# Deeper buffers in the prologue and other PSUM banks in the attention of a four-layer hybrid kernel

**Profile.** The page is one execution under the profiler, slowest core; times in us unless marked ns, Lnnn a source line. Parts: engine busy times, 40 slices in busy tenths (PEclk is TensorE's granted clock), DMA queues, the critical chain, the costliest instruction groups (busy, mean ns, idle before and its releaser), DMA issues.

```text
span 9358.2 us, 85279 instructions; the slowest of 8 cores (9294.8 to 9358.2 us)
## 1 busy us (share of the span) xinstructions
PE 4957.7 (53%) x21232; PEld 2040.4 (22%) x21232; DVE 3305.1 (35%) x6508; ACT 2357.8 (25%) x3568; POOL 148.5 (2%) x234
## 2 busy tenths in 40 slices
PE   0226646566465564244516556555666666644555
PEld 0213223232232322011202112111111121211222
DVE  0444444444545444355513322332211111014444
ACT  0113132131221312100011101124554665740111
POOL 2000000000000000000020000000000000000000
PEclk9556657567576575566757767666777787876766
DMA  6431101011011010200052222110000000002111
GB/s 96 101 97 42 56 7 62 31 31 62 1 62 44 19 62 10 54 36 36 36 88 72 76 71 69 53 46 28 23 32 32 4 29 32 1 19 54 39 41 39
DMA packets 336298, 419.97 MB, mean 45 GB/s; under 512 B 120993, under 2 KB 181026, under 8 KB 335778
## 3 DMA queue, kind: packets, MB, share of 16 engines
q1 hardware_dynamic: 247314, 360.00, 12.1%
q0 software_dynamic: 88528, 54.52, 3.7%
HBM read 331.39 MB, written 119.87 MB: 48 GB/s over the span
## 4 chain that ended last, share of the span: by engine, by line
PE 35%; DVE 24%; ACT 17%; DMA 11%; issue 10%; DVEq 1%; SPq 1%; POOL 1%; ACTq 1%; POOLq 0%
ACT pt_sb L191 11%; PE pEF L191 10%; PE pCD L191 8%; PE pB L191 8%; PE pA L191 7%; ACT D L191 3%; DVE y L191 2%; DVE t1b L191 2%; DMA wtmp<-win_l 2%; DVEq L189 1%; DMA xtm<-x 1%; ACT tr L191 1%; DMA wq_sb<-wqkv_l 1%; DVE xn L191 1%; PE pT L191 1%
## 5 line engine op out<-in xcount | busy, mean ns | idle before, releaser
L191 ACT ACTIVATE pt_sb<-pEF,ebias 128x1024 bf16<-128x1024 f32 (+1 forms) x640 | 631.9, 987 | 961.1 <-PE pEF L191 900.7
L191 PE MATMUL pA<-pt_sb,vb 128*65 128x512 bf16 (+3 forms) x1152 | 468.5, 407 | 353.5 <-ACT pt_sb L191 276.6
L191 DVE TENSOR_TENSOR pt_sb<-pt_sb,mask01b 128x128 bf16<-128x128 bf16 x512 | 115.2, 225 | 1528.2 <-ACT pt_sb L191 1503.3
L191 ACT ACTIVATE pt_sb<-pCD,ebias 128x1024 bf16<-128x1024 f32 (+2 forms) x640 | 611.3, 955 | 112.3 <-PE pCD L191 29.4
L191 PE MATMUL pB<-pt_sb,vb 128*65 128x512 bf16 (+3 forms) x1152 | 467.5, 406 | 35.2 <-DVE pt_sb L191 29.4
L191 PE MATMUL pA<-r_t,wr_sb 128*128 128x512 bf16 x512 | 146.9, 439 | 633.2 <-DVE h L191 633.2
L191 PE MATMUL pEF<-qq_sb,K_sb 64*128 64x512 bf16 (+1 forms) x1152 | 271.1, 429 | 254.4 <-DVE den_t L191 189.5
L191 ACT ACTIVATE D<-pEF,cumcT 128x128 f32<-128x128 f32 x512 | 188.7, 369 | 851.4 <-PE pCD L191 814.8
L191 DVE TENSOR_TENSOR Gm<-E,Gmsk 128x1024 bf16<-128x1024 f32 x128 | 156.8, 1225 | 557.5 <-ACT E L191 557.5
L191 PE MATMUL pA<-xn,wq_sb 128*128 128x512 bf16 x768 | 226.5, 448 | 222.8 <-DMA wq_sb<-wqkvb_h 121.3
L191 ACT ACTIVATE sig_t<-pA 128x512 bf16<-128x512 f32 x64 | 38.2, 597 | 1135.5 <-PE pA L191 1135.4
(11 more groups left out here) (246 smaller groups left out, 8490.3 us busy)
## 6 DMA issues: line engine op xcount, KB each, us to landing
winm<-winb_h SPq DMA_DIRECT2D x272, 256.0 KB, 2.6
wq_sb<-wqkvb_h SPq DMA_DIRECT2D x192, 256.0 KB, 2.6
xrtB<-xres SPq DMA_DIRECT2D x16, 2048.0 KB, 8.6
xrtC<-xres SPq DMA_DIRECT2D x16, 2048.0 KB, 10.0
xtm<-x SPq DMA_DIRECT2D x32, 512.0 KB, 4.3
xres<-xcs SPq DMA_DIRECT2D x32, 512.0 KB, 3.0
xrt<-xres SPq DMA_DIRECT2D x8, 2048.0 KB, 10.5
xres<-xrt SPq DMA_DIRECT2D x8, 2048.0 KB, 6.9
```

Source lines behind the costliest of these rows:

```text
L191: ins = getattr(h, ent[1])(*ent[2], **ent[3])
```

**Old kernel.**

| what | value |
|---|---|
| time, median of 2 runs | 9354.8 us (9331.53 to 9378.07) |
| the profiled execution's own time | 9359.71 us |
| its span in the profile, slowest core | 9358.2 us |
| the other cores' spans | 9294.8 to 9345.8 us |
| TensorE matmul busy | 4957.7 us (53%) |
| VectorE busy | 3305.1 us (35%) |
| ScalarE busy | 2357.8 us (25%) |
| mean DMA rate | 45 GB/s |

**Computes.**

```python
x = x + mamba2(layernorm(x))      # in_proj, conv of 4 taps, silu, state scan, gate, norm, out_proj
x = x + rwkv_ffn(layernorm(x))
x = x + attention(layernorm(x))   # below
x = x + rwkv_ffn(layernorm(x))

# attention: 16 heads of 64, rope on q and k
att = einsum('bhqd,bhkd->bhqk', q, k) / sqrt(64)
att = where(causal, att, -inf)
y = einsum('bhqk,bhkd->bhqd', softmax(att), v)
out = y @ w_proj + b_proj
```

**Change tried.** In the prologue the buffers xtm, xnt, xcs, xns and stat go from two to four, and the PSUM banks alternate from tile to tile (A, B with E, F; T1 with T2; C with D). In the attention the query tile gets a second buffer, the exponentials a third slot, and the wait for banks A and B goes from the first scores of a head pair to its first value matmuls. Normalization, projection and the sums use banks A and B in place of C to F. The reciprocals stand as 128x64 in place of 16x512. The bfloat16 copies for the sums share memory with yraw.

```diff
-    xtm = ...("xtm", [128, 2 * DM], F32)
+    xtm = ...("xtm", [128, 4 * DM], F32)
...
-        b = j % 2
+        b = j % 4
...
-        if j >= 2:
-            w = [w_tdone[j - 2], w_xnapply[j - 2]]
+        if j >= 4:
+            w = [w_tdone[j - 4], w_xnapply[j - 4]]
...
+        bka, bkb = ("A", "B") if j % 2 == 0 else ("E", "F")
+        bkt1 = "T1" if j % 2 == 0 else "T2"
+        bkc = "C" if j % 2 == 0 else "D"
...
-    qq_sb = al("qq_sb", [128, NCH * 512], BF16)
-    pt_sb = al("pt_sb", [128, 4 * 512], BF16)
+    qq_sb = al("qq_sb", [128, 2 * NCH * 512], BF16)
+    pt_sb = al("pt_sb", [128, 6 * 512], BF16)
...
-    den16 = al("den16", [16, 512], F32)
+    den16 = al("den16", [128, 64], F32)
...
-    xb_t = al("xb_tC", [128, 2 * 512], BF16)
-    x2b = al("x2bC", [128, 2 * 512], BF16)
+    xb_t = yraw[:, 0:2 * 512]
+    x2b = yraw[:, 2 * 512:4 * 512]
...
-        w = [st_q] + (w_c1done if qm == 0 else [w_lastS])
-        ld_qq = S.dma("sync", qq_sb, tile_view(c.q_hbm, qlo, MEGA), waits=w, ch="c2q")
+        qsl = qq_sb[:, (qm % 2) * NCH * 512:(qm % 2 + 1) * NCH * 512]
+        w = [st_q] + (w_c1done if qm == 0 else []) + \
+            ([w_q_used[qm - 2]] if qm >= 2 else [])
+        ld_qq = S.dma("sync", qsl, tile_view(c.q_hbm, qlo, MEGA), waits=w, ch="c2q")
...
-                    s0 = 2 * (kt % 2)
+                    s0 = 2 * (kt % 3)
...
                         if kt <= 1:
-                            w += bgw(c, "AB"[half]) + [ld_qq]
+                            w += [ld_qq]
...
-                        if (kt % 2, half) in w_pv_slot:
-                            wl.append(w_pv_slot[(kt % 2, half)])
+                        if (kt % 3, half) in w_pv_slot:
+                            wl.append(w_pv_slot[(kt % 3, half)])
...
+                        wpv = [w_exp.pop((pkt, half))]
+                        if pkt == 0:
+                            wpv += bgw(c, bky)
                         S.op("tensor", "matmul", pb[bky][0:65, off:512],
                              vb[:, pkt * 1040 + h * 65:pkt * 1040 + h * 65 + 65],
                              psl, start=(pkt == 0), stop=(pkt == nkt - 1),
-                             skip_group_check=True, waits=[w_exp.pop((pkt, half))])
+                             skip_group_check=True, waits=wpv)
...
-            S.op("tensor", "matmul", pb["C"][0:64, 0:512], c.onesrb[0:1, 0:64],
+            S.op("tensor", "matmul", pb[rbk][0:64, 0:512], c.onesrb[0:1, 0:64],
...
-            bk = ("E", "F", "C", "D")[mo % 4]
+            bk = "AB"[mo % 2]
...
+            if cc == 0:
+                w.append(w_wp_used[qm * NCH + NCH - 1])
...
-            S.op("tensor", "matmul", pb["C"][0:1, 0:512], c.onescb, xsl2,
+            S.op("tensor", "matmul", pb["A"][0:1, 0:512], c.onescb, xsl2,
```

More of the change, by code:

```diff
@@ L398, in phase0 @@
     a_sb = st0.enter_context(nc.sbuf_tensor("a_sb", [32, T], F32)).ap()
-    xtm = st0.enter_context(nc.sbuf_tensor("xtm", [128, 2 * DM], F32)).ap()
+    xtm = st0.enter_context(nc.sbuf_tensor("xtm", [128, 4 * DM], F32)).ap()
     x2t = st0.enter_context(nc.sbuf_tensor("x2t", [128, DM], F32)).ap()
[L401 to L404, removed]
+    xnt = st0.enter_context(nc.sbuf_tensor("xnt0", [128, 4 * DM], BF16)).ap()
+    xcs = st0.enter_context(nc.sbuf_tensor("xcs", [128, 4 * DM], F32)).ap()
+    xns = st0.enter_context(nc.sbuf_tensor("xns", [128, 4 * DM], BF16)).ap()
+    statb = st0.enter_context(nc.sbuf_tensor("stat", [128, 32], F32)).ap()
     w_xstore = {}
@@ L441, in phase0 @@
         w_xnapply[j] = S.ms("vector")
+        bka, bkb = ("A", "B") if j % 2 == 0 else ("E", "F")
+        bkt1 = "T1" if j % 2 == 0 else "T2"
+        bkc = "C" if j % 2 == 0 else "D"
         for cc in range(NCH):
-            bk = "A" if cc < 4 else "B"
+            bk = bka if cc < 4 else bkb
             w = (bgw(c, bk) + [ld]) if cc % 4 == 0 else []
@@ L448, in phase0 @@
                 w_tp = S.ms("tensor")
-                w2 = [w_tp] + ([w_xstore[j - 2]] if (j >= 2 and cc == 3) else [])
+                w2 = [w_tp] + ([w_xstore[j - 4]] if (j >= 4 and cc == 3) else [])
                 S.op("scalar", "copy", xc_s[:, (cc - 3) * 128:(cc + 1) * 128],
@@ L454, in phase0 @@
         for cc in range(NCH):
-            w = bgw(c, "T1") + [w_xnapply[j]] if cc == 0 else []
+            w = bgw(c, bkt1) + [w_xnapply[j]] if cc == 0 else []
             if j == 0 and cc == 0:
                 w.append(w_g)
-            S.op("tensor", "transpose", pb["T1"][:, cc * 128:(cc + 1) * 128],
+            S.op("tensor", "transpose", pb[bkt1][:, cc * 128:(cc + 1) * 128],
                  xn_t[:, cc * 128:(cc + 1) * 128], c.idb, waits=w)
@@ L461, in phase0 @@
         w2 = [w_tp]
[L462 to L465, removed]
+        if j >= 4:
+            w2 += [w_nstore[j - 4], w_xnsdone[j - 4]]
+        S.op("vector", "tensor_copy", xn_s, pb[bkt1][:, 0:1024], waits=w2)
+        bgs(c, bkt1, S.ms("vector"))
         w_xns = S.now("vector")
-        w = [w_wdt, w_xns] + bgw(c, "C")
+        w = [w_wdt, w_xns] + bgw(c, bkc)
         for kc in range(NCH):
-            S.op("tensor", "matmul", pb["C"][0:32, 0:128],
+            S.op("tensor", "matmul", pb[bkc][0:32, 0:128],
                  c.wdt_sb[:, kc * 128:kc * 128 + 32], xn_s[:, kc * 128:(kc + 1) * 128],
@@ L475, in phase0 @@
         S.op("vector", "tensor_copy", dtr_sb[:, j * 128:(j + 1) * 128],
-             pb["C"][0:32, 0:128], waits=[w_mm])
-        bgs(c, "C", S.ms("vector"))
+             pb[bkc][0:32, 0:128], waits=[w_mm])
+        bgs(c, bkc, S.ms("vector"))
         w_xstore[j] = S.dma("sync",
@@ L1409, in phaseC @@
     st1.close()
-    qq_sb = al("qq_sb", [128, NCH * 512], BF16)
-    pt_sb = al("pt_sb", [128, 4 * 512], BF16)
+    qq_sb = al("qq_sb", [128, 2 * NCH * 512], BF16)
+    pt_sb = al("pt_sb", [128, 6 * 512], BF16)
     yraw = al("yraw", [128, NCH * 512], BF16)
-    o_t = al("o_tC", [128, 2 * 512], F32)
     den_t = al("den_t", [1, 2 * 512], F32)
-    den16 = al("den16", [16, 512], F32)
+    den16 = al("den16", [128, 64], F32)
     denb_t = al("denb_t", [1, 2 * 512], BF16)
-    xb_t = al("xb_tC", [128, 2 * 512], BF16)
-    x2b = al("x2bC", [128, 2 * 512], BF16)
+    xb_t = yraw[:, 0:2 * 512]
+    x2b = yraw[:, 2 * 512:4 * 512]
     denb_h = c.denb_h
@@ L1430, in phaseC @@
     w_wp_used = {}
+    w_q_used = {}
     for qm in range(NMEGA):
         qlo = qm * MEGA
-        w = [st_q] + (w_c1done if qm == 0 else [w_lastS])
-        ld_qq = S.dma("sync", qq_sb, tile_view(c.q_hbm, qlo, MEGA), waits=w, ch="c2q")
+        qsl = qq_sb[:, (qm % 2) * NCH * 512:(qm % 2 + 1) * NCH * 512]
+        w = [st_q] + (w_c1done if qm == 0 else []) + \
+            ([w_q_used[qm - 2]] if qm >= 2 else [])
+        ld_qq = S.dma("sync", qsl, tile_view(c.q_hbm, qlo, MEGA), waits=w, ch="c2q")
         w = ([w_xrt2] if w_xrt2 else [w_xrt_done]) + ([st_x] if st_x else [])
@@ L1445, in phaseC @@
                     N = 512 - off
-                    s0 = 2 * (kt % 2)
+                    s0 = 2 * (kt % 3)
                     pair = "EF" if kt % 2 == 0 else "CD"
                     for half in range(2):
-                        bks = ("E", "F", "C", "D")[s0 + half]
+                        bks = ("E", "F", "C", "D")[2 * (kt % 2) + half]
                         rows = slice(half * 64, half * 64 + 64)
@@ L1454, in phaseC @@
                         if kt <= 1:
-                            w += bgw(c, "AB"[half]) + [ld_qq]
+                            w += [ld_qq]
                         S.op("tensor", "matmul", pb[bks][:, 0:N],
                              K_sb[rows, cc * T + kt * 128:cc * T + (kt + 1) * 128],
-                             qq_sb[rows, cc * 512 + off:(cc + 1) * 512],
+                             qsl[rows, cc * 512 + off:(cc + 1) * 512],
                              start=True, stop=True,
@@ L1500, in phaseC @@
                              psl, start=(pkt == 0), stop=(pkt == nkt - 1),
-                             skip_group_check=True, waits=[w_exp.pop((pkt, half))])
-                        w_pv_slot[(pkt % 2, half)] = S.ms("tensor")
-            w_pvA = w_pv_slot.get(((nkt - 1) % 2, 0))
-            w_pvB = w_pv_slot.get(((nkt - 1) % 2, 1))
+                             skip_group_check=True, waits=wpv)
+                        w_pv_slot[(pkt % 3, half)] = S.ms("tensor")
+            w_pvA = w_pv_slot.get(((nkt - 1) % 3, 0))
+            w_pvB = w_pv_slot.get(((nkt - 1) % 3, 1))
             w_lastS = w_pvB
@@ L1544, in phaseC @@
                           c.denb_h[0:1, (2 * cc + 1) * 512:(2 * cc + 2) * 512], ch="cdn")
-            w = bgw(c, "C") + [ldb, w_ldb]
-            S.op("tensor", "matmul", pb["C"][0:64, 0:512], c.onesrb[0:1, 0:64],
+            rbk = "AB"[cc % 2]
+            w = bgw(c, rbk) + [ldb, w_ldb]
+            S.op("tensor", "matmul", pb[rbk][0:64, 0:512], c.onesrb[0:1, 0:64],
                  denb_t[0:1, 0:512], start=True, stop=True, waits=w)
-            S.op("tensor", "matmul", pb["C"][64:128, 0:512], c.onesrb[0:1, 0:64],
```

(22 more changed lines are left out.)

**Predicted.** Waits on the chain, chiefly between attention head pairs, were taken to cost the time: 127 us there plus 23 us of reciprocals gave 150 us, 9205 us; with 10 us counted for TensorE's clock, 9195 us, range 9125 to 9270.

**Outcome.** The kernel now needs 1.9% less time.

The changed kernel takes 9196.5 us in the median of 11 runs (9164.5 to 9225.3), the kernel before, timed beside it, 9373.2 us in the median of 10. The ratio is 0.9808, 95% interval 0.9783 to 0.9833: faster by about 180 us (157 to 203), with 2% inside the interval, against a forecast of 9195 us.

The account below looks back on a forecast made before the run.

Parts of the forecast that it names:

- 56 boundaries times 2.27 us: Attention, between head pairs: scores and exponential run under the 2.97 us of copies, 2.27 us less each time, 127 us.
- TensorE's clock: Attention, after head-pair gaps: a shorter gap may keep the clock up, at most 56 us in all, 10 counted.
- The reciprocals: Attention, once per query tile: 3.35 us on 16 partitions becomes an estimated 0.45 us on 128, 23 us in all.
- What should bring nothing: Deeper prologue buffers, second query buffer, third slot of exponentials, projection on two banks: no gain from any.
- the deeper buffers: Prologue: each tile's 4.60 us input wait stays, its load issued behind the previous tile's stores; no gain.
- way to a slower kernel: Attention's steady part: work in the gap costs clock, 1152 steps at 1.53 not 1.26 us, +311 us; slower by over 2% 0.04.

**Why the prediction was right.**

**The main cause.** Between two head pairs the first scores of the next pair no longer wait until VectorE has copied out both value accumulators; only the first value matmul does. In the kernel before TensorE waited 189.5 us for those copies on core 7, in 56 waits; the view of the tile den_t, the denominators, before the change:

```profile
who waited for it (us, times):
  PE pEF L191: 189.5, 56
```

With that one wait moved and nothing else, the attention's stretch from its first to its last denominator fell from 2291.9 to 2166.8 us, 125.1 us, and the time to 0.984 of before (0.9791 to 0.9889). With the whole change but this wait put back, the time was 0.9983 of before (0.9949 to 1.0017). The forecast was 56 boundaries times 2.27 us = 127 us, read from one boundary as the distance from the end of the copies to the first value matmul, less a short issue time. The measured 125.1 us are 2.23 us a boundary; in the walks over head pairs alone, without the stages between query tiles, it is 1590.8 - 1461.6 = 129.2 us, 2.31 a boundary. The mechanism came out because the boundary has one chain: the copies took 2.97 us in both kernels, scores and exponential about 2 us, and when the second was put under the first, the longer remained. After the change the first value matmul starts 0.14 us after the last copy, so the copies are what bounds the boundary now. That the size came out so near is in part luck: the first value matmul came forward by 2.38 us in the median boundary, more than forecast, and TensorE's clock took some of it back (below).

**The reciprocals.** The forecast was a fall from 3.35 to an estimated 0.45 us, once in each of eight query tiles, 23 us. They take 0.55 us, and the layout of 128x64 in place of 16x512 alone shortened the stretch, which holds seven of them, by 17.6 us. The direction and the size hold. In these rows VectorE's time follows the elements of a partition, not the number of partitions: 64 elements on 128 partitions took 0.55 us, 512 on 16 took 3.34 us, and the copies of 512 elements took 0.69 us on one partition and on 64 alike. The Trainium skill's page "VectorE: DVE Perf Modes" (section "Why `tensor_reduce` can't reduce along partition axis") says that each of the 128 partition lanes is an independent pipeline; the trace agrees, with the numbers just given.

**What should bring nothing.** The forecast gave nothing to the rest of the change. In the attention this held to within what can be measured: the moved wait and the reciprocals' layout together, in the kernel before, have a stretch of 2146.3 us, the whole change 2146.1 us. The third slot of exponentials, the second query buffer and the projection on two banks are not seen in it. The query load still makes TensorE wait 64.0 us in eight waits on core 7, where it was 64.9 us: it is issued behind the stores that end the query tile, and a second buffer does not move it ahead of them.

In the prologue the forecast gave nothing to the deeper buffers because each input load is issued behind the previous tile's stores, on one in-order queue. That reason held. With four buffers the third input load still goes out after the second tile's stores, at 262.07 us on core 0, where the kernel before issued it at 260.69, each about 10 us behind the core's first dt matmul:

```profile
23.35 0.72 SPq L191 DMA_DIRECT2D xtm<-x  x1
259.98 0.36 SPq L191 DMA_DIRECT2D xres<-xcs  x1
261.66 0.36 SPq L191 DMA_DIRECT2D xn_h<-xns  x1
262.07 0.57 SPq L191 DMA_DIRECT2D xtm<-x  x1
```

This is the queue of SyncE on core 0 after the change. But "nothing" was 5 us too little: from its first to its last dt matmul the prologue took 403.7 us before and 398.8 us after, in the mean of cores 0 to 5, whose input loads landed in 3.9 to 4.0 us in the median in both. The same 5 us stands between all cores of the six kernels that were profiled, four with two buffers and two with four, wherever cores of both kinds have the same landing time:

| median landing of the input loads, us | two buffers, us (cores) | four buffers, us (cores) |
|---|---|---|
| 3.9 | 403.7 (6) | 398.4 (6) |
| 4.0 | 407.4 (3) | 402.3 (5) |
| 4.1 | 408.8 (9) | 403.9 (3) |

With two buffers every core has three to ten tiles that take 14 us and more, where the usual tile takes about 13 us; with four buffers 14 of 16 cores have none and two have one. So the prologue's part of the change brings this. Which of the waits lifted there it was, of the buffers or of the PSUM banks, was not tried.

**TensorE's clock.** The forecast allowed up to 56 us if a shorter gap between head pairs kept the clock up, and counted 10. This term failed: nothing of it came. After the boundary the value matmul still takes 0.61 us, not the 0.38 us of the steady part, and the next ones start 1.58 and 1.53 us apart, as before. The steady part in the timeline, after the change:

```profile
7508.40 0.38 PE L191 MATMUL pA<-pt_sb,vb 128*65 128x512 bf16 x1 [0.49 <-ACT pt_sb L191]
```

In the chain of the kernel before, core 7, that part begins here:

```profile
7611.55 0.56 PE pA L191
...
7612.91 1.12 ACT pt_sb L191
```

From the first value matmul to the first exponential in its 1.26 us rhythm it is 7507.14 - 7502.52 = 4.62 us, where it was 7612.91 - 7608.44 = 4.47 us. Over the boundaries of query tiles three to eight on all cores, 336 in each kernel, the value matmuls of bank A ran at the slow pace for 3.7 steps in the mean after the change, and for 3.4 before. At 1.53 in place of 1.26 us a step that is a loss of some 4 us in 56 boundaries (an estimate from these numbers), where a gain of 10 was counted. The granted clock of core 7 after the change, behind a boundary and in the steady part (window, length in us, busy us and instructions of PE, PEld, DVE, ACT, POOL, then granted clock, DMA share, GB/s):

```profile
7503.00:7506.00 3.00, 3.00 (x10) 0.66 (x8) 0.00 (x0) 1.38 (x2) 0.00 (x0) 0.50 0.00 1
7515.00:7530.00 15.00, 10.96 (x48) 3.68 (x48) 0.00 (x0) 13.36 (x12) 0.00 (x0) 1.00 0.00 0
```

It is 0.50 behind the boundary and 1.00 later, that is 1.2 and 2.4 GHz; in the kernel before, the same two places (7609 to 7612 and 7620 to 7635 us) show the same 0.50 and 1.00. The forecast's way to a slower kernel, that work moved into the gap would cost the clock in the steady part, did not come either: the exponentials keep 1.26 us. The Trainium skill's page "TensorE: Matmul & The Clock Gate" (section "What's actually happening") gives the array these two clocks; the trace agrees, with the 0.61 and 0.38 us of one and the same matmul. After the change the clock still falls at a boundary: on core 7 it was 1.00 from 7496 to 7499 us, 0.66 from 7499 to 7502 and 0.50 from there, with TensorE idle for 1.99 us just before the first value matmul of the pair at 7502.52.

**The sum.** The total lies nearer to the forecast than its terms do, and that is luck. The forecast of 9195 us was 9355 us, the time known before, less 160. The kernel before, timed again beside the changed one, took 9373 us, and the gain was about 180; the two differences, some 20 us each, cancel in the total. Of the gain the traces account for about 154 us: 145.8 in the stretch, 2.8 for the eighth reciprocal behind it, 5 in the prologue. The timed gain has an interval from 157, so about 25 us is not located. The two profiled executions, on which the account rests, differ by 9359.7 - 9213.0 = 146.7 us; the one before lies 13 us below the median of its kernel and the one after 17 us above. Scatter of that size is on record: from the prologue's last tile to the first copy of a denominator, where all six profiled kernels do the same work, the mean of the cores is 5299.1 us in one profile and 5329.5 in another. So scatter between executions can cover the difference; that it does is argued and not shown.

**What to carry to other kernels.**

Put a wait for an accumulator on the first instruction that writes the accumulator, not on the first of its loop: everything between the two can then run while the last result is copied out. What this gains is read from one boundary, the shorter of the two chains, times the number of boundaries. A deeper buffer does not bring a load forward that stands behind waiting stores in its queue: look there first. Here four buffers in place of two, with the banks that alternate, brought the prologue 5 of 404 us, and a second query buffer nothing that can be seen.

**What the runs showed of the hardware.**

A copy of one partition's 512 elements from PSUM took VectorE 0.69 us, as long as a copy of 64 partitions, so nearly half of the 2.97 us that now bound a boundary goes into two rows of denominators.

At a boundary after the change TensorE idled 2.02 us, right behind two pairs of score matmuls, and its value matmuls then took over 0.6 us for four steps; they did so for three steps at the boundary of the kernel before that is shown, after an idle time of 3.38 us. Cutting the idle time to that extent did not bring the higher clock back sooner: 3.7 slow steps in the mean of 336 boundaries, against 3.4.
